# The end of the eight-pair loop in a retention-plus-MoE kernel: seat scatters ahead of the last norm's scales, and another order on VectorE

### What is the reference?

```python
def attn(x):                                    # x: 16 sequences x 256 tokens x 256, float32
    q, k, v, g = (x @ w + b for each of w_q, w_k, w_v, w_g)
    q, k = theta_shift(q, sin, cos), theta_shift(k, sin, cos)
    ret = (einsum('bhnd,bhsd->bhns', q, k / scale) * decay_mask) @ v
    ret = (ret - mean) / sqrt(var + eps)        # per head of 32
    return (silu(g) * (ret * gn_weight + gn_bias)) @ w_o + b_o

def ffn(x):
    score = sigmoid(top-1 logit of x @ router_w.T), 0 for the other experts
    gate, up = split((x * score) @ gate_up_proj[e])
    routed = (up * silu(gate)) @ down_proj[e]
    return silu(x @ shared_gate_w) * (x @ shared_up_w) @ shared_down_w + routed

x = layernorm(x + attn(x))
x = layernorm(x + ffn(x))
```

### What does the change do?

It acts in steps 8 and 9. GpSimd does `take_seats(6)` before `norm_scales(7)`. VectorE does `choose(6)` between the two halves of the head norm, and `find_seats(6)` before the gate product; TensorE ranks before it transposes y. The output sums and the statistics alternate by halves. `plan_early` moves up, and two expert weight subtractions (`expert_lo(1)` and `(2)`) move down, the first behind a wait for `nmr_ok`, which `norm_scales` raises. The last pair's x is transposed tile by tile as ScalarE writes it. In `last_products` of step 9 a loop of two products is written out, in the same order.

```diff
--- before.py
+++ after.py
@@ -573,7 +573,7 @@
 
             def x1_hi(f):
                 for k in range(KT):
-                    act.wait_ge(sig.x1T_ps, f + 1)
+                    act.wait_ge(sig.x1T_ps, KT * f + k + 1)
 
                     act.wait_ge(sig.gu_ps, 2 * FT * f)
                     act.wait_ge(sig.lgT_ps, f)
@@ -624,7 +624,7 @@
 
                 if x1_of(f) is x1:
                     act.wait_ge(sig.x1_out, 16 * f)
-                    act.wait_ge(sig.x1T_ps, f)
+                    act.wait_ge(sig.x1T_ps, KT * f)
                     act.wait_ge(sig.zs_ok, 2 * f)
                 for q in range(TILES):
                     nc.scalar.activation(x1_of(f)[:, q, :], x_res[:, q, :], ACT.Identity, bias=nmr[:, q:q + 1],
@@ -849,10 +849,10 @@
                 if has(a):
                     group_rstd(a)
                     residual(a)
+                if has(f) and t <= PAIRS:
+                    take_seats(f)
                 if t == PAIRS:
                     norm_scales(a)
-                if has(f) and t <= PAIRS:
-                    take_seats(f)
 
             pool.wait_ge(sig.plan_ok, 2)
             expert_rest(5, EXPERTS)
@@ -975,11 +975,11 @@
                                             retT[:, i, :].rearrange("p (h d) -> p h d", d=HD), X, ALU.add)\
                         .then_inc(sig.var_ok, 1)
 
-            def group_norm(a):
+            def group_norm(a, halves=range(2)):
                 if a == 0:
 
                     dve.wait_ge(sig.zrow_out, 16)
-                for i in range(2):
+                for i in halves:
                     dve.wait_ge(sig.rstd_ok, 2 * a + i + 1)
 
                     dve.wait_ge(sig.yT_ps, a)
@@ -1068,8 +1068,8 @@
                 shared_product(f, 0)
                 shared_product(f, 1)
                 expert_lo(3, 6)
-                for j in range(2, FT):
-                    shared_product(f, j)
+                shared_product(f, 2)
+                shared_product(f, 3)
                 expert_lo(4, 7)
 
             def counted(first_, add):
@@ -1290,16 +1290,21 @@
                     if t < PAIRS:
                         choose(f)
                         shared_product(f, 1)
-                    group_norm(a)
+                        group_norm(a)
                     if t == PAIRS:
+                        group_norm(a, [0])
+                        choose(f)
+                        group_norm(a, [1])
                         shared_product(f, 1)
-                        choose(f)
+                        find_seats(f)
                         gated(a)
                     shared_product(f, 2)
-                    find_seats(f)
+                    if t < PAIRS:
+                        find_seats(f)
                     if t == PAIRS:
-                        output_sum(a)
-                        statistics(a)
+                        for i in range(2):
+                            output_sum(a, [i])
+                            statistics(a, [2 * i, 2 * i + 1])
                         moments(a)
                     if t == 3:
                         expert_lo(EXPERTS - 2, 1)
@@ -1307,8 +1312,10 @@
                         expert_lo(EXPERTS - 1, 2)
                     shared_product(f, 3)
                     if t == PAIRS:
+                        plan_early()
+
+                        dve.wait_ge(sig.nmr_ok, PAIRS)
                         expert_lo(1, 4)
-                        expert_lo(2, 5)
                 if t == 1:
                     shared_weights_lo()
                 if has(a) and t < PAIRS:
@@ -1325,7 +1332,7 @@
                     if t <= PAIRS:
                         shared_sum(f, 1)
                     if t == PAIRS:
-                        plan_early()
+                        expert_lo(2, 5)
                 if t == 1:
                     output_sum(a, [0])
                     statistics(a, [0, 1])
@@ -1517,7 +1524,8 @@
                 last.then_inc(sig.rn_ps, 1)
 
             def x1_transposes(f):
-                pe.wait_ge(sig.x1_ok, TILES * (f + 1))
+                if f < PAIRS - 1:
+                    pe.wait_ge(sig.x1_ok, TILES * (f + 1))
 
                 if f == PAIRS - 1:
                     pe.wait_ge(sig.z_ok, 2 * PAIRS)
@@ -1525,11 +1533,22 @@
                     pe.wait_ge(sig.retT_ok, 2 * (f + 2))
                     if f == 0:
                         pe.wait_ge(sig.prod_ok, 4 * 2 + 2)
-                for k in range(KT):
+                def turn_tile(k, q):
+                    return nc.tensor.transpose(x1_duo(f)[:, k, q * P:(q + 1) * P],
+                                               x1_of(f)[:, q, k * P:(k + 1) * P], ident[:, :])
+
+                if f == PAIRS - 1:
                     for q in range(TILES):
-                        last = nc.tensor.transpose(x1_duo(f)[:, k, q * P:(q + 1) * P],
-                                                   x1_of(f)[:, q, k * P:(k + 1) * P], ident[:, :])
-                last.then_inc(sig.x1T_ps, 1)
+                        pe.wait_ge(sig.x1_ok, TILES * f + q + 1)
+                        for k in range(KT):
+                            last = turn_tile(k, q)
+                            if q == TILES - 1:
+                                last.then_inc(sig.x1T_ps, 1)
+                else:
+                    for k in range(KT):
+                        for q in range(TILES):
+                            last = turn_tile(k, q)
+                        last.then_inc(sig.x1T_ps, 1)
 
             def router(f):
                 pe.wait_ge(sig.x1T_lo, KT * (f + 1))
@@ -1693,9 +1712,10 @@
                     gate_up_shared(f, 1, 1)
                     gate_up_shared(f, 2, 0)
                     if t == PAIRS:
+                        rank(f)
                         y_transposes(a)
                     gate_up_shared(f, 2, 1)
-                    if t <= PAIRS:
+                    if t < PAIRS:
                         rank(f)
                     gate_up_shared(f, 3, 0)
                     if t == PAIRS:
```

### What did one profiled run look like?

How to read it: one execution, slowest core, us unless ns; L and a number is a source line. 1 busy time by engine, 2 the same in 40 slices (tenths; PEclk the granted TensorE clock), 3 DMA queues, 4 the chain that set the end, 5 groups by cost and what they waited for, 6 DMA issues and landing times.

```text
span 598.0 us, 10880 instructions
## 1 busy us (share of the span) xinstructions
PE 564.2 (94%) x3622; PEld 460.3 (77%) x3622; DVE 372.5 (62%) x800; ACT 210.2 (35%) x378; POOL 300.2 (50%) x312
## 2 busy tenths in 40 slices
PE   5998999999999999999998999799999999999991
PEld 4777787787887887887885778588888888888870
DVE  4888966877877857757655686155644444444441
ACT  3433531542542423423324752123333333333330
POOL 1444581581681661661761566246765555555532
PEclk9999999999999999999999999899999999999996
DMA  7901205204203203201652225822343222222200
GB/s 265 328 22 37 71 2 71 72 0 72 72 1 71 72 2 71 72 0 36 210 214 66 112 85 127 266 55 71 65 96 82 74 73 77 79 80 81 80 27 18
DMA packets 36997, 50.46 MB, mean 84 GB/s; under 512 B 10528, under 2 KB 29472, under 8 KB 36800
## 3 DMA queue, kind: packets, MB, share of 16 engines
q1 hardware_dynamic: 27696, 31.24, 18.4%
q0 software_dynamic: 6048, 15.39, 9.1%
q10 hardware_dynamic: 3200, 3.15, 1.6%
HBM read 36.21 MB, written 13.96 MB: 84 GB/s over the span
## 4 chain that ended last, share of the span: by engine, by line
PE 84%; issue 7%; POOL 3%; DVE 2%; DMA 1%; ACT 1%; POOLq 0%; ACTq 0%; DVEq 0%
PE duo L1400 47%; PE duo L1740 11%; PE duo L1601 8%; PE duo L1454 4%; PE duo L1476 3%; PE duo L1750 3%; PE duo L1416 1%; PE duo L1594 1%; PE duo L1542 1%; PE duo L1515 1%; PE duo L1530 1%; DMA raw_qk<-L_attn_w_k 1%; POOL seat_d L832 1%; PE duo L1584 1%; PE duo L1639 1%
## 5 line engine op out<-in xcount | busy, mean ns | idle before, releaser
L1400 PE MATMUL duo<-w_gu_hi,xsT 128*128 x312 | 107.4, 405 | 0.0
L1400 PE MATMUL duo<-x1T,wsgu 128*128 128x512 f32 x384 | 93.4, 395 | 0.0
L1400 PEld LDWEIGHTS duo<-x1T,wsgu 128*128 128x128 f32 x384 | 70.9, 188 | 15.2
L1350 DVE SCALAR_TENSOR_TENSOR eh<-duo,seat,e_act 128x512 f32<-128x512 f32 x39 | 29.3, 751 | 77.0 <-PE duo L1400 67.5
L1740 PE MATMUL duo<-w_dn,ehT 128*128 x312 | 73.9, 380 | 0.8 <-ACT ehT L747 0.8
L765 POOL TENSOR_TENSOR turned<-turned,swapped 128x1024 f32<-128x1024 f32 x16 | 38.1, 2401 | 69.3 <-DVE swapped L944 69.3
L884 POOL DMA_INDIRECT out_rows<-of,seat x39 | 39.7, 1017 | 55.9 <-DVE of L1369 52.7
L1400 PEld LDWEIGHTS duo<-w_gu_hi,xsT 128*128 128x128 f32 x312 | 58.8, 188 | 11.4
L1740 PEld LDWEIGHTS duo<-w_dn,ehT 128*128 128x128 f32 x312 | 56.3, 190 | 7.1 <-issue 1.0
L1400 PE MATMUL duo<-w_gu,xsT 128*128 x156 | 60.6, 389 | 0.0
L1601 PE MATMUL duo<-wsd,hT 128*128 128x256 f32 x256 | 58.5, 387 | 0.0
(11 more groups left out here) (160 smaller groups left out, 1027.7 us busy)
## 6 DMA issues: line engine op xcount, KB each, us to landing
w_gu<-L_ffn_gate_up_proj SPq DMA_DIRECT2D x8, 1024.0 KB, 7.4
x_in<-x_t SPq DMA_DIRECT2D x8, 512.0 KB, 6.4
x_res<-L_attn_x SPq DMA_DIRECT2D x8, 512.0 KB, 4.1
xz_d<-zs SPq DMA_DIRECT2D x8, 512.0 KB, 5.5
xz_d<-x SPq DMA_DIRECT2D x7, 512.0 KB, 4.9
w_dn<-L_ffn_down_proj SPq DMA_DIRECT2D x4, 512.0 KB
w_dn<-L_ffn_down_proj ACTq DMA_DIRECT2D x4, 512.0 KB
rot<-rotation SPq DMA_DIRECT2D x1, 1024.0 KB, 8.2
```

The costliest lines, as they stand in the source:

```text
L1350: nc.vector.scalar_tensor_tensor(out=eh[:, :], in0=duo[s % 2][:, 1, :], scalar=f32(seat[:, s, :])[:, 2:3], in1=e_act[:, :], op0=ALU.mult, ...
L1400: last = mm(out_, left(a, k), right(b, k), start=start and k == 0 and n == 0, stop=stop and k == kt - 1 and n == len(PASSES) - 1)
```

### What were the times without the change?

| | |
|---|---|
| time, median of 3 runs | 599.88 us (598.93 to 600.22) |
| profiled execution | 600.01 us, its span 598.0 us |
| TensorE (PE) busy | 564.2 us, 94% of the span |
| VectorE (DVE), ScalarE (ACT), GpSimd (POOL) busy | 372.5, 210.2, 300.2 us |
| chain that ended last | TensorE 84%, issue 7%, GpSimd 3%, VectorE 2% |
| mean granted clock of TensorE | 0.988 |

### Faster or slower?

Change in run time: -0.35%.

The changed kernel takes 598.39 us (median of 20 runs, 595.50 to 601.01) against 600.20 us before (20 runs, 598.93 to 602.74). The ratio is 0.9965, with a 95% interval from 0.9952 to 0.9978: 1.8 us faster where 6.7 us were forecast, and above the range of 591.2 to 596.5 us. The 20 executions differ in TensorE's mean granted clock: the two at 0.992 and 0.993 took 595.5 us, those at 0.985 to 0.987 took 598.8 to 601.0 us.

The account below looks back on a forecast made before the run. TensorE was taken to bound the kernel. From 599.9 us, 1.2 us (last x), 3.8 us (slot 0's rows) and 1.7 us (slow clock) were subtracted, giving 593.2 us, range 591.2 to 596.5.

Parts of the forecast that it names:

- the prediction's sum: Whole kernel: 599.9 - 1.2 - 3.8 - 1.7 = 593.2 us, from two TensorE waits and the slow clock behind the second.
- The wait for the first slot's rows and the slow clock behind it: TensorE at 374.35 us, before slot 0: 3.77 us wait goes, plus 1.7 us lost to the 0.57 clock in the next 4 us.
- The wait for the last x: TensorE at 352.03 us, waiting for ScalarE's normed last x: tile-by-tile transposes save the whole 1.20 us.
- The scatters in GpSimd's idle time: Seventh pair's scores and scatters fill GpSimd's 8.77 us idle; scatters end at least 11 us earlier, first gather some 7 us.
- The waits for the last x and for slot 0's rows were put down to GpSimd's order: Before the steady expert slots: both TensorE waits, 1.20 and 3.77 us, were said to hang on GpSimd's order.
- VectorE's other order delays the head norm's second half and the gate by about 0.7 us, which TensorE mostly covers: Last head norm and gate: about 0.7 us delay, mostly covered by TensorE's other products; no term in the sum.
- The first down product was taken to follow at once: Start of the expert slots: the sum has no term for a wait for down weights ahead of the first down product.
- the case for a slower kernel: Scatters beside VectorE's work hold scales to about 353 us; clock drops, slot 0 waits for rows or weights: about 602 us; 0.06.

Follow-up runs that it names:

- a second trace: The changed kernel run again with no edit: 597.94 us (12 runs), ratio 0.9953 to the kernel before.

### Why was the prediction wrong?

The main cause: the change takes away the wait it aims at, but brings two waits that the prediction's sum did not have, and they return most of the gain. Behind the 3.77 us in which TensorE waited for the first slot's rows lay a second limit, the landing of the experts' down weights, which the change does not bring forward. With both new waits all but gone (VectorE's small copy of the running counts moved to a later place, the gathers of slots 3 and 4 held until the weights had landed) the kernel took 595.06 us against 600.97 us before in the same runs, a ratio of 0.9904; the changed kernel has 0.9965.

- **The wait for the first slot's rows and the slow clock behind it, 3.8 + 1.7 us: right.** From the last shared down products to the first product of slot 0 TensorE needed 12.34 us before and 6.94 us after, 5.40 us less against 5.5 us forecast. The wait is gone, and the granted clock from 378 to 382 us is 1.00 where it was 0.57.

- **The wait for the last x, 1.2 us: right in size, by another way than the one given.** It was to go because x is transposed tile by tile. In the trace ScalarE had written the last tile at 354.03 us (351.95 + 2.08), and TensorE, busy until then, came to the transposes at 354.12 us, so the tiles were hardly needed one by one. What had become shorter is the way to them: from the end of the output product to the last tile 5.88 us, against 7.27 us before. Of that, 0.87 us lies in the scales and 0.52 us ahead of them: GpSimd's last product for the scales took 1.22 us before, beside a weight subtraction of VectorE that has now moved behind it, and 0.34 us after. Nor did this wait hang on GpSimd's order, as was said: with that order alone put back it stayed away.

- **The scatters in GpSimd's idle time: right in mechanism, smaller in size.** They ended at 347.58 us, before the last norm's scales, which then waited 2.46 us for late moments. The first gather, counted from the seventh pair's router product, came 3.4 us earlier (36.86 us against 40.25 us), not some 7 us. It stands behind GpSimd's weight subtraction, which waited 8.90 us for ScalarE and began no earlier than before (32.08 us against 31.60 us); what went is the 4.02 us for which the gather had waited for its seats. With VectorE's copy moved the gather came some 6 us earlier (34.10 us). In all five traces with the new order TensorE had no wait for the rows.

- **The waits for the last x and for slot 0's rows were put down to GpSimd's order: about half right.** With the two repairs named above, TensorE needs 45.02 us from the router product to the first product of slot 0, with the order put back 48.04 us, and before the change 51.48 us. So the order is worth 3.0 of the 6.5 us there; the rest came with the other edits, which were not tried apart.

- **"VectorE's other order delays the head norm's second half and the gate by about 0.7 us, which TensorE mostly covers": failed.** A copy of 8 numbers per partition, which moved with the choice of experts to between the two halves of the norm, began 0.02 us after GpSimd's addition of the residual and lasted 2.36 us, not 0.16 us, as long as that addition. Counted from the router product the norm's second half began 2.35 us later than before (9.78 us against 7.43 us), not 0.7 us. TensorE waited 1.62 us for the norm, and in the first trace its granted clock then fell to half (0.51 in the 2 us from 340 us, 1.2 of 2.4 GHz), so that twelve products took 4.52 us where another execution needs 3.01 us. With the 1.20 us saved at the last x that is 1.62 + 1.51 - 1.20 = +1.93 us; the trace has +1.68 us from the router product to the last shared down products. In a second trace, with the same wait and no low clock, it is +0.10 us (39.24 against 39.14 us). With the copy moved by two operations that stretch fell to 38.07 us and the wait was gone; the norm's second half then began 0.12 us later than before, so the choice of experts ahead of it costs next to nothing. The Trainium skill, in "SBUF — State Buffer", section "Who interferes with whom", lists a copy on VectorE among the operations that can take a port pair shared with GpSimd, and says that whoever comes first holds it for its whole instruction. The trace agrees with 2.36 us for both.

- **The first down product was taken to follow at once: the step that was missing.** The weights were named only in the case for a slower kernel, and not in the sum. The loads of six experts' down weights are issued when TensorE ends its last shared gate-up product. Up to the first down product TensorE then has 14.5 us of other work (369.56 to 385.56 us less the wait of 1.48 us). Before, its wait for the rows and the slow clock hid the loads. After, nothing hides them: beside the gathers they take 15.8 us, with the DMA engines full at 354 to 367 GB/s from 374 to 382 us; in a second execution 16.8 us, and the wait was 2.45 us. With only two gathers held back the weights landed after 14.7 us, the wait fell to 0.35 us, and the kernel took 596.17 us against 600.30 us before in the same runs (ratio 0.9922).

- **Why the copy moved alone, or GpSimd's order put back alone, shows nothing.** With the copy moved alone the kernel took 597.50 us, no measurable gain over the changed one: TensorE came to the first down product earlier and waited 2.93 us for the weights, with a granted clock of 0.51 to 0.64 in the 4 us behind. With GpSimd's order put back alone it took 598.75 us, no measurable loss: it waited 2.41 us for the rows, and not for the weights. With both repairs in (the copy moved and two gathers held back) GpSimd's order shows its worth: put back there, the ratio goes from 0.9904 to 0.9966, 3.7 us, and the traces have 2.5 us.

- **The sum.** The trace of the changed kernel has 2.30 us less from the seventh pair's router product to the second down product: +1.68 - 5.40 + 1.42 us. With both repairs in, the trace has 6.27 us less (64.37 to 58.10 us), near the 6.7 us forecast. So the saving was sized about right, and the forecast lacked the two waits that stood behind and beside it.

What stays open: the executions of the changed kernel spread from 595.5 to 601.0 us, and the longer ones have the lower mean clock. Estimated from these means, 0.993 against 0.987 over 594 us is 3.6 us, so the clock would account for most of the spread. The traces taken are of 596.15 and 595.81 us; where the clock of the longest falls was not seen. Open too is what the last of the down weights waits for when the DMA engines are nearly idle, as below.

### What carries over to other kernels?

When a change takes away the last wait ahead of a steady stretch, list what else that stretch needs and when it lands: the next of them becomes the limit, and the gain ends there. A small operation that is moved to another place meets other neighbours; look at what GpSimd does in that microsecond before a copy is put ahead of something that TensorE waits for. An edit that changes nothing measurable, as GpSimd's order did here, can be worth microseconds once the limit behind it is gone (3.7 us here), so try it with that limit out of the way.

### What did the hardware show that was not expected?

- VectorE's copy of 128 x 8 numbers waited out a whole GpSimd addition: 2.36 us beside one of 2.36 us, 1.13 us when it began 1.27 us later, 0.16 us elsewhere. Its product from PSUM beside the same addition took its usual 0.69 us.
- The same holds for a weight subtraction of VectorE with both inputs in SBUF: it took 5.50 us when it began 1.27 us into GpSimd's of 4.61 us, 2.66 us when it began 0.52 us before the end of one, and 2.28 us without it.
- The same wait of 1.62 us on TensorE was followed by some 3.5 us near half clock (1.2 of 2.4 GHz) in one execution and by none in three others. A wait of 2.93 us was followed by it in one execution, and one of 2.45 us was not.
- The down weights land some time after the DMA engines have stopped being full. With two gathers of 262 KB held back the stretch at over 300 GB/s ended 13.0 and 13.2 us after the first issue, without that 14.2 to 14.5 us after it, near the 1.4 us that 0.52 MB take at 366 GB/s. From there to the first down product it was 1.5 to 1.6 us in three of the five traces, and 2.5 and 2.8 us in two; in the longest the engines moved 30 GB/s in the 2 us from 382 us.
